# Adjacency loads of a graph layer: eight transfers of 128 KB for a tile in place of four of 256 KB

## The diff under test

The direct half of a tile is loaded in eight transfers of 128 KB, first block 0 for the quadrants 0, 2, 1, 3, then block 1 for the same, and VectorE waits for 128 counts a tile in place of 64. The destination, the bytes, the queue, the engine that issues and the wait for the buffer are those of before.

```diff
                 if t >= 2:
                     sp.wait_ge(s_mD, t - 1)
-                for g in range(G):
-                    sp.dma_start(stage[Q * g:Q * g + Q, s], adj_v[t // B, t % B, g, :, 0:2, :]).then_inc(s_adj[s], 16)
+                for b in range(2):
+                    for g in (0, 2, 1, 3):
+                        sp.dma_start(stage[Q * g:Q * g + Q, s, b, :], adj_v[t // B, t % B, g, :, b, :]).then_inc(s_adj[s], 16)
...
-                dve.wait_ge(s_adj[s], 64 * (div(t, u, known, 0, 2) + 1))
+                dve.wait_ge(s_adj[s], 128 * (div(t, u, known, 0, 2) + 1))
```

## What the kernel has to compute

```python
def graph(x, adj):                       # adj: 4096 x 4096 int32
    mask = (adj > 0).astype(x.dtype)
    deg = jnp.sum(mask, axis=1, keepdims=True)
    agg = mask @ x / jnp.maximum(deg, 1.0)
    combined = jnp.concatenate([x @ W_self + b_self, agg @ W_nb + b_nb], axis=-1)
    return jax.nn.relu(combined @ W_comb + b_comb)

def experts(x):
    topk_scores, topk_idx = jax.lax.top_k(x @ Wg + bg, 2)
    topk_w = jax.nn.softmax(topk_scores, axis=-1)
    h = jax.nn.gelu(jnp.einsum('nd,edh->neh', x, W1) + b1, approximate=False)
    y = jnp.einsum('neh,ehf->nef', h, W2) + b2
    return jnp.sum(topk_w[:, :, None] * jnp.take_along_axis(y, topk_idx[:, :, None], axis=1), axis=1)

x = x + graph(layernorm(x), adj)
x = x + experts(layernorm(x))
```

## Where the time went without the edit

| what | value |
|---|---|
| time, median of 3 runs | 549.79 us (546.47 to 554.65) |
| the profiled execution: its time, its span | 542.88 us, 541.1 us |
| busy share of the span | PE 81%, VectorE 72%, GpSimd 56%, ScalarE 45% |
| bytes moved, mean rate | 122.46 MB, 226 GB/s |
| share of the chain that ended last: direct adjacency load | 13% |
| the same: gathered adjacency load | 7% |
| the same: load of the expert weights | 6% |

### One profiled run, no edit

How to read it: one execution, slowest core, us unless ns; L and a number is a source line. 1 busy time by engine, 2 the same in 40 slices (tenths; PEclk the granted TensorE clock), 3 DMA queues, 4 the chain that set the end, 5 groups by cost and what they waited for, 6 DMA issues and landing times.

```text
span 541.1 us, 12629 instructions
## 1 busy us (share of the span) xinstructions
PE 440.3 (81%) x4130; PEld 381.2 (70%) x4130; DVE 389.6 (72%) x1186; ACT 242.0 (45%) x371; POOL 304.8 (56%) x314
## 2 busy tenths in 40 slices
PE   3349977999798897997969979885499999998730
PEld 2238965888686785885858858775388989996620
DVE  2177834448677687986878869897777777779982
ACT  3215826123333243342524234331368888886640
POOL 2075598415234276684773756736776667664570
PEclk9859996999898998998998989999599999999975
DMA  9992378609999999999999999939777656589665
GB/s 231 207 233 79 79 158 229 160 2 244 262 241 260 241 273 280 277 304 283 269 298 265 293 283 284 300 103 293 242 240 218 178 160 184 171 273 399 195 209 155
DMA packets 47119, 122.46 MB, mean 226 GB/s; under 512 B 9033, under 2 KB 18125, under 8 KB 46032
## 3 DMA queue, kind: packets, MB, share of 16 engines
q1 hardware_dynamic: 29584, 68.28, 47.7%
q0 software_dynamic: 16080, 50.49, 31.6%
q10 hardware_dynamic: 1392, 2.88, 2.2%
HBM read 96.52 MB, written 26.93 MB: 228 GB/s over the span
## 4 chain that ended last, share of the span: by engine, by line
DMA 30%; DVE 26%; PE 26%; issue 7%; POOL 3%; ACT 3%; SPq 2%; DVEq 1%; POOLq 0%; ACTq 0%
DMA stage<-in_adj_dram 13%; PE bank L1312 7%; PE bank L1332 7%; DMA stage<-in_adj_dram,gidx 7%; DMA wst<-in_L_ffn_W_dram 6%; PE bank L1219 5%; DVE mask L815 4%; DMA bg_bc<-in_L_ffn_bg_dram 3%; PE bank L1299 3%; PE bank L1210 2%; PE bank L1211 2%; DVE maskT L822 2%; DVE w L958 2%; DVE xh L896 1%; ACT mask L664 1%
## 5 line engine op out<-in xcount | busy, mean ns | idle before, releaser
L1210 PE MATMUL bank<-z_flat,maskT 128*128 128x257 f16 x1024 | 235.7, 280 | 0.0
L1211 PE MATMUL bank<-z_lo,maskT 128*128 128x256 f16 x1024 | 235.5, 279 | 0.0
L1210 PEld LDWEIGHTS bank<-z_flat,maskT 128*128 128x128 fp8e4 x1024 | 102.5, 100 | 14.4
L1211 PEld LDWEIGHTS bank<-z_lo,maskT 128*128 128x128 fp8e4 x1024 | 102.5, 100 | 13.7
L638 POOL DMA_INDIRECT pair_out<-rows,enum x78 | 81.5, 1044 | 45.8 <-ACT rows L733 18.3
L557 POOL DMA_INDIRECT stage<-in_adj_dram,gidx x64 | 67.0, 1047 | 43.0 <-ACT mask L664 16.0
L568 POOL DMA_INDIRECT dispatched<-rows,slot x64 | 68.5, 1070 | 34.9 <-issue 17.0
L664 ACT ACTIVATE mask<-stage,m 128x2048 fp8e4<-128x2048 int32 x32 | 64.0, 2001 | 39.6 <-DMA stage<-in_adj_dram,gidx 39.6
L710 ACT CAST rows<-xh 128x256 f16<-128x256 f32 x32 | 13.0, 405 | 138.6 <-DVE xh L886 138.6
L622 POOL TENSOR_TENSOR rs<-ve,mhalf 128x1 f32<-128x1 f32 x32 | 32.7, 1023 | 62.2 <-DVE ve L911 61.9
L1312 PE MATMUL bank<-stage,w 128*128 128x256 f16 x468 | 59.0, 277 | 5.4 <-DVE stage L1091 5.3
(11 more groups left out here) (179 smaller groups left out, 583.0 us busy)
## 6 DMA issues: line engine op xcount, KB each, us to landing
stage<-in_adj_dram SPq DMA_DIRECT2D x128, 256.0 KB, 9.4
stage<-dispatched SPq DMA_DIRECT2D x39, 260.0 KB, 3.0
wst<-in_L_ffn_W_dram SPq DMA_DIRECT2D x16, 256.0 KB, 15.2
z_lo<-pair_out SPq DMA_DIRECT2D x4, 1024.0 KB, 6.4
dispatched<-pad SPq DMA_DIRECT2D x15, 260.0 KB
out_dram<-x_sb SPq DMA_DIRECT2D x28, 128.0 KB
maskT<-pair_out SPq DMA_DIRECT2D x3, 1024.0 KB, 9.0
x_sb<-in_x_dram ACTq DMA_DIRECT2D x6, 256.0 KB, 10.0
```

The costliest lines, as they stand in the source:

```text
L1210: mm(acc[u % 2][:, 0:D + 1], a, z_hi[:, i, :], start=(i == 0), stop=False)
L1211: last = mm(acc[u % 2][:, 0:D], a, z_lo[:, i, :], start=False, stop=(i == NT - 1))
```

## On the chip

The kernel after the change takes 532.32 us (median; 529.35 to 536.37), the kernel before in the same session 551.63 us (546.42 to 557.98).

A forecast was written before the change was run, and what follows sets the result against it. The prediction had VectorE's own work and TensorE pacing the adjacency stage, the DMA only now and then. Later issue costing 0 to 8 us and alternation returning 0 to 9 us summed to about -1 us: 549 us, range 541 to 559 us.

The forecast's parts named there:

- What bounds the stage: Adjacency stage: VectorE's own work and TensorE set the pace; the DMA finishes last only once in about four tiles.
- The gain from alternation: Adjacency stage: finer alternation between quadrants and a fairer share for the gathers give back 0 to 9 us.
- The cost of the added issues: SyncE's 128 added issues: the later issue costs 0 to 1 us at each of eight bound tiles, 0 to 8 us.
- the gathers a fairer share: Adjacency stage's gathers: a fairer share for them, counted with finer alternation in the 0 to 9 us given back.
- The reserve: TensorE idles nearly 30 us over the 200 us from 150 to 350; the 0 to 9 us gain is part of it.

## Review

### Why the prediction was wrong

The main cause of the 3.3%: from 150 us on the adjacency stage was bound by the rate of the DMA engines (a DMA share of 1.04 before and 1.04 to 1.05 after, with means from 150 to 300 us of 273 GB/s before and 293 GB/s after), and that rate changed with the order in which successive transfers go to the quadrants of 32 partitions in SBUF. With eight transfers to the quadrants 0, 1, 0, 1, 2, 3, 2, 3 the kernel took 554.78 us, and with the middle two quadrants exchanged (0, 2, 0, 2, 1, 3, 1, 3) 531.8 us; a 4 KB row of the direct loads took 261 and 228 ns. With the destinations of one and the sources of the other the time went with the destinations (561.21 and 535.8 us). For this kernel, with many transfers queued beside gathers, the order is worth choosing: between these two pairings it raised the rate from 268 to 293 GB/s, 9%.

- What bounds the stage. This is the step that failed first. The forecast had VectorE and TensorE setting the pace and the DMA binding only once in four tiles, since the chain of waits showed two waits for the adjacency between 200 and 260 us and VectorE had waited only 9.4 us for the direct loads. But those two waits, 17.14 and 16.75 us, are 56% of the 60 us, and from 120 to 340 us the chain spends 59% on waits for the adjacency, the gathers and the expert weights: the length of the waits counted and not their number. The cost also stood under other names: VectorE waited 10.8 us for ScalarE's mask, which waited 39.6 us for gathers, and 12.7 us for the expert weights. After the change VectorE's wait for the direct loads was still 9.3 us, but the other two of its waits were 2.2 and 9.3 us: 12.0 us less, where the time from the first mask to the last fell by 13.6 us in the same traces.
- The gain from alternation, put at 0 to 9 us, is the term that was mis-sized. With four transfers of 256 KB in the order 0, 2, 1, 3 alone, the kernel took 536.88 us against 548.0 us: 11 us. Alternating every 128 KB in place of 512 KB is worth 23.0 us: the two kernels with eight transfers to 0, 1, 0, 1, 2, 3, 2, 3 and to 0, 2, 0, 2, 1, 3, 1, 3 differ in nothing else (554.78 and 531.8 us).
- The cost of the added issues, put at 0 to 8 us, was right in size. Eight transfers of 128 KB with the order of places as before took 551.25 us against 548.0 us, a ratio of 1.0073 (1.0016 to 1.013), about 4 us. That smaller transfers as such give the gathers a fairer share is not borne out by the same run: the gathers landed in 10.7 us there and in 10.6 us before. What the gathers gained with the change (rows of 237 ns instead of 246 ns) came with the order: in the two kernels of the last point, alike in size and number of transfers, these rows took 254 and 238 ns.
- The sum of these two measured terms, -23 + 4 = -19 us, agrees with the measured change (19.3 us between the medians, 18.1 us by the ratio); the forecast had about -1 us.
- The reserve was misread. The forecast put TensorE's idle time from 150 to 350 us at nearly 30 us; the busy times of the four stretches (45.83, 42.38, 45.49 and 45.22 us, the last from the line below, where TensorE's is the first busy time) leave 21.1 us. And the part of it that the loads could free was guessed from one wait and not from the rate. The DMA moved 251 to 288 GB/s in these stretches and 399 GB/s in a later slice of the same trace (487 to 500.5 us). That slice carried two thirds of its bytes in rows of 8 KB, so it shows only that the engines can move more than they did, not that these 4 KB rows could; no row of the trace before gave alternation its price.

```profile
300.00:350.00 50.00, 45.22 (x440) 39.29 (x438) 42.25 (x150) 18.54 (x20) 33.43 (x31) 0.97 1.04 288
```

Why a row takes longer where more goes to one side in succession (261 against 228 ns) is not shown; the records of these traces don't name the DMA engine. No run paired quadrant 0 with 3 and 1 with 2, so the runs don't tell a change of side from a step of exactly 64 partitions. Whether the order of reading has a small share of its own is open too: with the change's destinations and the sources in order 0, 1, 2, 3 the ratio was 0.977 (0.9697 to 0.9843), the change's own 0.9672 (0.9627 to 0.9717).

### What to carry to other kernels

Where a tile is loaded in pieces that each cover only some partitions, let successive pieces go to partitions below 64 and from 64 on in turn, in steps as fine as the issuing engine has room for (a direct row took 260 ns with 512 KB to one side in succession, 250 ns with 256 KB and 228 ns with the 128 KB of the change; no finer step was tried); where the order can be had with no more transfers, try it first, as it alone had about two thirds of the gain here (536.88 against 548.0 us). In a stage like this one, with a DMA share of 1.04 whether it moved 268 or 293 GB/s, read the GB/s and the time of one row, not the share and not one engine's wait for one load: with the quicker rows of the change VectorE's wait for the changed loads stayed (9.4 us before, 9.3 us after), and its waits for ScalarE's mask and for the expert weights fell, by 8.6 and 3.4 us. In a chain of waits, add up the lengths: two waits of 17 us in 60 us are more than half of the time.

### What the runs showed of the hardware that had not been expected

- The order of the destinations changes the rate of the same bytes: 268 GB/s with the pairs 0, 1 and 2, 3 against 293 GB/s with the pairs 0, 2 and 1, 3 (means from 150 to 300 us), at a DMA share of 1.04 in both. The busy share did not show the difference; the time of a row did.
- The step matters: with 512, 256 and 128 KB in succession on one side, rows of the direct loads took 260 to 265, 243 to 250 and 228 to 231 ns.
- Moving to another quadrant on the same side with every transfer brought nothing: 261 ns a row, and a time of 554.78 us against 550.9 us before.
- Transfers that were not touched gain with the rest: between the two pairings, which are alike in size and number, the expert weights' 256 KB landed in 13.9 and 10.0 us, and gathered rows took 254 and 238 ns.
